# Second layer of a graph network: products scattered by destination, the edge matrix applied once per node, three fetched tiles per group

### Which function is being tuned?

```python
def _L1_gnn_ref(v, e, edge_index, enet_w, enet_b, root, bias, gamma, beta):
    src, dst = (edge_index[0], edge_index[1])
    w = (e @ enet_w.T + enet_b).reshape(-1, IN_V, OUT_V)
    msg = jnp.einsum('ei,eio->eo', v[src], w)
    summed = jax.ops.segment_sum(msg, dst, num_segments=n)
    cnt = jax.ops.segment_sum(jnp.ones((msg.shape[0],), v.dtype), dst, num_segments=n)
    out = summed / jnp.clip(cnt, 1.0)[:, None]
    out = out + v @ root + bias
    mu = out.mean(axis=0)
    var = out.var(axis=0)
    out = gamma * (out - mu) * jax.lax.rsqrt(var + EPS) + beta
    return jnp.where(out >= 0, out, SLOPE * out)
...
h = jnp.maximum(_layernorm(x, axis=-1), 0.0)
x = x + _L1_gnn_ref(h, edge_attr_4, edge_index, L1_gnn_enet_w, ...)
```

### What was edited?

In the second layer each edge's source vector (16 values) is multiplied by its 4 attributes and kept beside them, 80 products per edge. These are scaled, split into two fp16 parts (ScalarE the high one, VectorE the low one) and scattered into an 80-row window of the node sums. After the last group one matmul per block of nodes with the 80 x 16 matrix `wz` gives the layer's sums. The transposes, the block-diagonal products and the messages of this layer are gone. Three tiles per group are fetched in place of four, five are gathered, and the products have four buffers in place of two.

```diff
     NP = GT - ND
     ND0 = (3, 2)
     MORE = tuple(GT // 2 - n for n in ND0)
+    ND1 = 3
     T = 816
     NG = T // GT
     EC = GT * 128
...
         jd = work[:, 7 * T:8 * T]
         src_i = work[:, 7 * T:8 * T].bitcast(i32)
         rd = work[:, 0:T]
-        sums_w = work[0:2 * F, 0:WIDTH]
+        sums_w = work[0:K1 * F, 0:WIDTH]
         tab_w = work[0:2 * F, WIDTH:WIDTH + WIDTH // 2].bitcast(fp16)
         outer = work[0:ROWS, :].rearrange("p (j u v) -> p j u v", u=F, v=F)
         stage = sb("stage", [128, 2, 7 * 128], fp16)
...
         bd_y1 = sb("bd_y1", [128, GT, K1 * F])
         bd_y2 = sb("bd_y2", [128, GT, K2 * F])
         wt = sb("wt", [128, 2, F])
+        wz = sb("wz", [K1 * F, F])
         bias = {n: sb("b_" + n, [ROWS, a.shape[0]]) for n, a in
                 dict(e1=fe_b1, e3=fe_b3, x1=fx_b1, x2=fx_b2, x3=fx_b3, c=c_bias, g=gamma, be=beta,
                      o=b_out).items()}
...
                    .rearrange("p (t s q f) -> p t s q f", t=GT, s=2, f=F) for b in range(2)]
         win = [sb(f"win{b}", [128, 2 * F], fp16) for b in range(2)]
         P9 = 2 * F - 2 * HID
-        ohm = [sb(f"ohm{b}", [128, GT, SPAN4], fp16) for b in range(2)]
+        PK = GT * K1 * F
+        ohm_all = sb("ohm", [128, 2 * GT * SPAN4], fp16)
+        ohm = [ohm_all[:, b * GT * SPAN4:(b + 1) * GT * SPAN4].rearrange("p (t m) -> p t m", m=SPAN4)
+               for b in range(2)]
+        prod = [ohm_all[:, 2 * k * PK:2 * (k + 1) * PK].bitcast(fp32).rearrange("p (t k i) -> p t k i", k=K1, i=F)
+                for k in range(4)]
+        prod_hl = [[ohm_all[:, (8 + 2 * k + p) * PK:(9 + 2 * k + p) * PK].rearrange("p (t c) -> p t c", c=K1 * F)
+                    for p in range(2)] for k in range(4)]
+        fetched_v = [prod[k][:, :, K1 - 1, :] for k in range(4)]
 
         bank = [ctx.enter_context(nc.psum_tensor(f"bank{i}", [128, 512], fp32)) for i in range(8)]
         acc = bank[4:6]
...
                 load(bd_e[HID * t:HID * (t + 1), t, :], fe_W2)
                 load(bd_e[GT * HID:GT * HID + 1, t, :], fe_b2.rearrange("(z n) -> z n", z=1))
             load(wt[:, :, :], w_tp.rearrange("(h p) w -> p h w", p=128))
+            for k in range(K1 - 1):
+                load(wz[k * F:(k + 1) * F, :], enet_w[:, k * F:(k + 1) * F])
+            load(wz[(K1 - 1) * F:K1 * F, :], enet_b)
 
             def store_array(a):
 
...
                         eng.wait_ge(s_di, q * DENSE_PER_ROUND + (DENSE_PER_ROUND + 1))
                         base = q * NG + NG
                         skewed(eng, [(0, load_by(base, ND0)), (0, load_x(base)), (2, load_m(base))])
-                    skewed(eng, [(0, load_by(L1_BASE, (ND, ND))), (2, load_m(L1_BASE))])
+                    skewed(eng, [(0, load_by(L1_BASE, (ND1, ND1))), (2, load_m(L1_BASE))])
                     skewed(eng, [(0, load_x(L1_BASE))])
                     skewed(eng, [(0, load_x(L2_BASE))])
                 else:
...
                     ins.then_inc(s_sp, 1)
                 skewed(eng, [(0, spread_group)])
 
-            def fetches(base, tab, dst, used, nd):
+            def fetches(base, tab, dst, used, nd, landed):
 
                 def fetch_group(g, b, pair):
-                    wait_reuse(eng, used, base, g, 1)
+                    slot = slot_of(b, pair) % len(dst)
+                    wait_reuse(eng, used, base, g, 1, len(dst) if b or len(dst) == 2 else len(dst) - 1)
                     at = rows[pair[1]]
                     if not b:
 
...
 
                     eng.tensor_tensor(spare[b][:, :], ones[0:1, 0:1], ones[0:1, 0:1], ALU.mult)
                     for t in range(nd[b]):
-                        eng.indirect_dma_start(dst[b][:, t, :], None, tab[:, :],
+                        eng.indirect_dma_start(dst[slot][:, t, :], None, tab[:, :],
                                                bass.IndirectOffsetOnAxis(at[:, b, t:t + 1], 0)) \
-                           .then_inc(s_gd[b], 16)
+                           .then_inc(landed[slot], 16)
                 skewed(eng, [(0, fetch_group)])
 
             def main(windows):
...
                     eng.wait_ge(s_srci, 1)
                     with eng.Fori(0, ROUNDS) as r:
                         eng.wait_ge(s_tw, r * 16 + 16)
-                        fetches(r * NG, tabB_dram, g1, s_in, ND0)
+                        fetches(r * NG, tabB_dram, g1, s_in, ND0, s_gd)
                     eng.wait_ge(s_tw, (ROUNDS + 1) * 16)
-                    fetches(L1_BASE, tabH_dram, gx, s_tr, (ND, ND))
+                    fetches(L1_BASE, tabH_dram, fetched_v, s_lo, (ND1, ND1), s_gv)
                 else:
                     with eng.Fori(0, ROUNDS) as r:
                         spreads(r * NG, r * NG, q7d, Q7, 2 * HID)
...
                                                     oh[1][b][:, c, at * 128:(at + 1) * 128], view[:, p, c, :, :],
                                                     start=(c == 0 and p == 0), stop=(c == 1 and p == 1))
                         mm.then_inc(s_gat, 4 * per_bank // NP)
+                return gather_group
+
+            def source_gathers(base):
+                view = tabH[:, :, :, :].rearrange("p k (h c) f -> p k c h f", c=2)
+
+                def gather_group(g, b, pair):
+                    eng.wait_ge(s_oh[1], base + g + 1)
+                    wait_reuse(eng, s_red, base, g, 4)
+                    for at in range(GT - ND1):
+                        to = (bank[2 * b], bank[2 * b + 1], ybank[b])[at // 2]
+                        for c in range(2):
+                            for p in range(2):
+                                mm = eng.matmul(to[:, (at % 2) * HI * F:(at % 2 + 1) * HI * F],
+                                                oh[1][b][:, c, at * 128:(at + 1) * 128], view[:, p, c, :, :],
+                                                start=(c == 0 and p == 0), stop=(c == 1 and p == 1))
+                        if at % 2 or at == GT - ND1 - 1:
+                            mm.then_inc(s_gat, (2, 1, 1)[at // 2])
                 return gather_group
 
             def lead(to, fresh=True):
...
                     mm.then_inc(s_sc, 1)
                 return scatter_group
 
+            def product_scatters(base, lbase):
+                m = K1 * F
+
+                def scatter_group(g, b, pair):
+                    k = slot_of(b, pair)
+                    eng.wait_ge(s_lm[k], loads_by(lbase, g, k))
+                    eng.wait_ge(s_lo, base + g + 1)
+                    if not b:
+                        wait_reuse(eng, s_ac, base, g, 1, 3)
+                    lead(acc[pair[1]], not b)
+                    for t in range(GT):
+                        for p in range(2):
+                            mm = eng.matmul(acc[pair[1]][0:m, 0:WIN], prod_hl[k][p][:, t, :], ohm8[k][:, t, :],
+                                            start=b == 0 and t == 0 and p == 0,
+                                            stop=b == 1 and t == GT - 1 and p == 1)
+                    mm.then_inc(s_sc, 1)
+                return scatter_group
+
+            def product_sums(done):
+
+                eng.wait_ge(s_ac, done)
+                for j in range(BLOCKS):
+                    mm = eng.matmul(bank[2][0:ROWS, j * F:(j + 1) * F], sums_w[:, j * ROWS:(j + 1) * ROWS], wz[:, :],
+                                    start=True, stop=True)
+                mm.then_inc(s_at, 1)
+
             def window_table(k, tab, f):
 
                 for c in range(4):
...
                                            ident[0:Q7 * F, 0:Q7 * F])
                 mm.then_inc(s_at, 1)
 
-            def turns(base, cols, src, ready, per, bank_free, fetched=False, to=ybank):
+            def turns(base, cols, src, ready, per, bank_free, to=ybank):
                 def turn_group(g, b, pair):
                     eng.wait_ge(ready, (base + g + 1) * per)
-                    if fetched:
-                        eng.wait_ge(s_gd[b], fetched_by(base, g, b))
                     bank_free(g)
                     eng.transpose(to[b][0:cols, 384:512], src(b), ident[:, :]).then_inc(s_tr, 1)
                 return turn_group
...
                         message_round(r, None)
 
                 eng.wait_ge(s_tab, ROUNDS + 1)
-                skewed(eng, [(0, rest_gathers(L1_BASE, tabH, 2, lambda b: (2 * b, 2 * b + 1)) if windows else
-                              gathers(L1_BASE, (tabH,), 2, (0,), L1_BASE)),
-                             (1, turns(L1_BASE, 128, turn16, s_red, 4, y_read(0, 2), windows)),
-                             (3, window_scatters(L1_BASE, 0, 2 * F, LOADS_1) if windows else
-                              scatters(L1_BASE, L1_BASE, Q4 * 2 * F, SPAN4)),
-                             (1, y_of(L1_BASE, 0, bd_y1, K1, 4))])
-                if windows:
-                    window_sums(L1_BASE + NG, 2 * F)
-                else:
+                if windows:
+                    skewed(eng, [(3, product_scatters(L1_BASE, LOADS_1)), (0, source_gathers(L1_BASE))])
```

(112 more changed lines are left out.)

### What did one profiled run look like?

The page is one execution under the profiler, slowest core; times in us unless marked ns, Lnnn a source line. Parts: engine busy times, 40 slices in busy tenths (PEclk is TensorE's granted clock), DMA queues, the critical chain, the costliest instruction groups (busy, mean ns, idle before and its releaser), DMA issues. The chain is left out here.

```text
span 3339.4 us, 91383 instructions
## 1 busy us (share of the span) xinstructions
PE 2675.7 (80%) x26869; PEld 2064.4 (62%) x26870; DVE 2431.1 (73%) x6623; ACT 895.7 (27%) x2869; POOL 1655.7 (50%) x2047
## 2 busy tenths in 40 slices
PE   0488888688887788885777777679999999799997
PEld 0466777577776677774555555456666666566666
DVE  3688888455554555555666666679999998899995
ACT  0266566322222222221111111122222222111111
POOL 2366666276764567764766676435555555000000
PEclk9878777687998779997888889789999999899997
DMA  6355555344543445541222222100000000011110
GB/s 74 80 153 153 152 154 155 74 112 107 121 118 78 92 106 120 120 113 35 50 49 50 49 50 49 34 18 20 22 20 20 22 20 18 26 31 31 31 31 7
DMA packets 303123, 231.10 MB, mean 69 GB/s; under 512 B 107212, under 2 KB 289996, under 8 KB 303052
## 3 DMA queue, kind: packets, MB, share of 16 engines
q1 hardware_dynamic: 251700, 222.59, 23.3%
q0 software_dynamic: 38560, 7.06, 4.9%
q10 hardware_dynamic: 12792, 0.55, 0.4%
HBM read 201.91 MB, written 28.11 MB: 69 GB/s over the span
## 5 line engine op out<-in xcount | busy, mean ns | idle before, releaser
L604 POOL DMA_INDIRECT g<-table_b,rows x765 | 773.8, 1012 | 209.6 <-issue 209.3
L857 PE MATMUL bank<-ohm,ohY 128*112 128x456 f16 x3264 | 670.8, 358 | 33.1 <-DVE ohY L1538 30.2
L857 PEld LDWEIGHTS bank<-ohm,ohY 128*112 128x112 f16 x3264 | 415.1, 130 | 244.2 <-DVE ohY L1538 32.4
L582 POOL TENSOR_TENSOR ohY<-parts,q7d 128x896 f16<-128x896 f16 x204 | 344.6, 1710 | 349.5 <-DVE parts L1528 349.5
L1550 DVE TENSOR_SCALAR ohm<-iota_m,m4s 128x456 f16<-128x456 f16 x1632 | 441.0, 422 | 21.2 <-PE bank L857 18.6
L604 POOL DMA_INDIRECT gx<-table_h,rows x408 | 391.6, 960 | 116.4 <-issue 115.8
L750 PE MATMUL bank<-tabB,ohY 128*128 128x126 f16 x4896 | 428.5, 249 | 5.7 <-DVE ohY L1434 3.6
L917 PE MATMUL bank<-bd_y,tT 128*128 128x288 f32 (+1 forms) x1224 | 400.5, 467 | 4.0 <-ACT tT L1093 3.8
L1511 DVE TENSOR_TENSOR yw<-bank,ea 128x256 f32<-128x256 f32 x612 | 244.8, 423 | 217.8 <-ACT yw L1143 203.7
L750 PEld LDWEIGHTS bank<-tabB,ohY 128*128 128x128 f16 x4896 | 365.4, 109 | 44.9 <-issue 21.5
L1514 DVE TENSOR_REDUCE msg<-yw 128x128 f32<-128x640 f32 (+1 forms) x204 | 342.8, 1681 | 7.0
(11 more groups left out here) (249 smaller groups left out, 3685.6 us busy)
## 6 DMA issues: line engine op xcount, KB each, us to landing
ohX<-onehots_x SPq DMA_DIRECT2D x408, 128.0 KB
ohX<-onehots_m SPq DMA_DIRECT2D x306, 128.0 KB
bcX<-rel_dst SPq DMA_DIRECT2D x102, 256.0 KB
bcY<-lo_src SPq DMA_DIRECT2D x103, 171.0 KB
bcY<-lo_src SPq DMA_DIRECT2D x103, 142.5 KB
onehots_x<-ohX SPq DMA_DIRECT2D x102, 128.0 KB
onehots_m<-ohX SPq DMA_DIRECT2D x102, 128.0 KB
g<-table_b,rows POOLq DMA_INDIRECT x765
```

Of the source, the lines that this page charges most:

```text
L582: ins = eng.tensor_tensor(spread7[b][:, :, p, :, :], parts[b][:, :, p * F:(p + 1) * F].unsqueeze(2).broadcast_to([128, GT, Q7, F]), q7s[:, ...
L604: eng.indirect_dma_start(dst[b][:, t, :], None, tab[:, :], bass.IndirectOffsetOnAxis(at[:, b, t:t + 1], 0)) \
L857: mm = eng.matmul(acc[p][0:Q7 * F, 0:SPAN7], spread7[b][:, t, p, :, :].rearrange("p q f -> p (q f)"), ohm[b][:, t, 0:SPAN7], start=first a ...
```

### What were the times without the change?

| what | value |
|---|---|
| time, median of 3 (lowest to highest) | 3315.16 us (3314.28 to 3328.69) |
| profiled execution: its time, its span | 3341.52 us, 3339.4 us |
| busy TensorE matmul | 2675.7 us (80%) |
| busy TensorE weight load | 2064.4 us (62%) |
| busy VectorE | 2431.1 us (73%) |
| busy ScalarE | 895.7 us (27%) |
| busy GpSimd | 1655.7 us (50%) |
| mean granted clock of TensorE | 0.89 |

### Faster or slower?

The kernel now needs 4.4% less time.

The changed kernel takes 3167.32 us (median; 3166.56 to 3192.57) against 3317.61 us (3314.28 to 3328.69) for the kernel before: a ratio of 0.956, 95% interval 0.9507 to 0.9612, about 150 us less. Its profiled execution took 3167.71 us.

What follows compares the result with a forecast made beforehand. The prediction took GpSimd's four fetches to bound the second layer at 5.95 us per group; with three engines level near 4.1, it took 4.35, so 102 x 1.6 = 163 us less: 3153 us, 8 in 10 between 3112 and 3200.

Steps and rivals of the forecast that it cites:

- GpSimd sets the pace: Old second-layer loop: GpSimd limits the 5.95 us group, with 5.00 us of fetches and gaps plus 0.32 of small operations.
- With four product buffers the fetch is no longer tied to the transpose: New second-layer loop: four product buffers free the fetch from waiting for the transpose, 0.44 us at the row copy before.
- The sums of the new loop: New second-layer loop, per group: GpSimd 4.07 us, TensorE 4.1, VectorE 4.03 and small waits, all level; 4.35 us taken.
- The gain: Second layer: 102 groups at 1.6 us less each, 163 us, all of it counting in the whole time.
- shorter end of the stage: Second layer's two ends: its end gets shorter and its start longer, which about cancel.
- The risk named: New second-layer loop: product, copy, low part and next fetch close into a loop, 6.2 us per group, 3340 us; slower 0.02.

### Why was the prediction right about the time and wrong about the cause?

**The main cause.** The second layer was held by a closed ring through three engines: select, transpose, copy, fp32 products, bias copy, multiply and reduction, and the select of the next group behind them in VectorE's program. A lap took 5.57 us at the higher TensorE clock and 6.87 us in a lap whose products ran at the lower one, 5.95 in the mean, while no engine was busy for more than 72%. That it was the ring is shown by the old kernel with only VectorE's order changed, so that the select no longer stands behind the multiply and reduction: 3273.19 us against 3323.32 (ratio 0.9833, 0.9788 to 0.9879). The change has no transpose and no fp32 product between a select and the next, so the ring is gone; and it issues three fetches, so that GpSimd's 4.18 us per group fit within the new loop's 4.25. Both parts are needed. Three fetches with the old ring took 3341.96 us against 3331.67 of the kernel before (ratio 1.0022, 0.9974 to 1.007). The new arithmetic with four fetches took 3296.9 us (0.9902, 0.9864 to 0.9939). Both together took 3167.32 us (0.956). The second layer was 648.6 us before, 644.5 and 620.1 with one part alone, and 485.1 with both. TensorE's granted clock rose as well, from 0.90 to 0.99 in the loop. No run holds it fixed, but at the higher level throughout the old lap would still be 5.57 us, so of the 1.70 us that a group became shorter the clock can account for 0.38 at most (an estimate from the two kinds of laps).

| kernel | second layer, us | what holds it |
|---|---|---|
| before | 648.6 | ring, 5.95 us per group |
| old, three fetches | 644.5 | ring |
| old, VectorE's order changed | 590.4 | four fetches, 5.33 us |
| old, order changed, three fetches | 468.7 | VectorE, 96% busy |
| new, four fetches | 620.1 | four fetches, 5.56 us |
| new, three fetches (the change) | 485.1 | VectorE, 4.25 us; GpSimd, 4.18, just below |
| new, two fetches | 479.9 | VectorE |

**"GpSimd sets the pace" (of the old loop).** This step failed. It was read from 5.0 us of fetches, 0.32 of small operations and a short wait for the transpose. But where GpSimd waits for the transpose it has finished before its buffer is free, and the transpose was late by the ring. When one of four fetches was taken out of the old kernel, the saved time turned up as a longer wait: 92.3 and 67.9 us in 500, where the old kernel had 36.7 and 13.3. The row that told the cause was VectorE's: 149 us in 500 until ScalarE's bias copy, which stood behind TensorE's product, which stood behind VectorE's own select.

**"With four product buffers the fetch is no longer tied to the transpose."** The untying held in part: in the new kernel GpSimd hardly waits, 4.7 and 0.6 us in 400. But the number of buffers was not tried by itself, so its share is open. The transpose mattered not to the fetch first but as a step of VectorE's ring.

**The sums of the new loop.** VectorE was put at 4.03 us and its waits, GpSimd at 4.07 and TensorE at 4.1, and the loop at 4.35. Measured were 4.25 for the loop. VectorE's rows add up to 3.95, with 0.70 for the product (0.69 forecast) and 0.88 for the low part (0.83). GpSimd came to 4.18, as a fetch took 1.04 us in place of 0.96. TensorE was mis-sized: the 16 scatter matmuls took 1.11 us (1.5 forecast) and the gathers 2.12 (2.43 forecast). A gather matmul took 106 ns at the granted clock of 0.99, after 122 ns at 0.90 before; with four fetches in the new kernel it took 146 ns at 0.81. TensorE came to about 3.4 us per group with the small leading matmul, and so was no third engine level with the other two.

**The gain.** The forecast was 102 x 1.6 = 163 us, and the stage gave 163.5, but the whole time fell by 150 us from median to median; the profile of before was an execution 24 us above its median. The near exact agreement of the stage is partly luck: with 5.95 and 4.25 us per group the loop alone gives 102 x 1.70 = 173 us, and some 10 us were lost at its two ends, which the forecast let cancel. The "shorter end of the stage" was wrong. From VectorE's last addition to the node sums to the end of the stage it was 20.4 us before and 27.1 after, since VectorE now waits 11.1 us for the 28 matmuls with the small matrix (56 fp32 passes in the trace), where it waited 3.3 us for the transposes of the sums. Before, then after:

```profile
2158.77 0.48 DVE L1574 TENSOR_SCALAR W<-bank,sc 114x256 f32<-114x256 f32 x1 [3.29 <-PE bank L830]
```

```profile
1988.76 0.68 DVE L1819 TENSOR_SCALAR S<-bank,sc 114x448 f32<-114x448 f32 x1 [11.10 <-PE bank L867]
```

**The risk named**, a ring of product, copy, low part and next fetch at 6.2 us, did not come true. VectorE's wait for ScalarE's copy is 18.1 us in 89 groups, 0.2 us each.

**How the gain might have been had more cheaply.** In the old kernel, changing only the order of VectorE's steps gave 50 us (3273.19 us, ratio 0.9833). With three fetches besides, and without gathering the tile left out, it took 3163.08 us, and its second layer 468.7 us. The tile's gather would cost VectorE, its limit, 33.3/88 = 0.38 us for the select and some 0.05 for wider one-hots, 102 x 0.43 = 44 us; so the old arithmetic in the new order with all its work would take about 510 us for the stage, against 485. This is an estimate and was not run: it would leave the new arithmetic about 25 us of the 163.

**Busy shares and gaps.** In the old loop the matmuls were busy for 72% of the time, GpSimd for 70% and VectorE for 68%, and relieving GpSimd of a quarter of its fetches changed nothing (ratio 1.0022). The Trainium skill, "Perfetto Trace Analysis", section "Identifying the Most-Contended Engine", says to take the engine with the highest occupancy and improve it first, and not to judge TensorE's headroom by the busy time of its matmuls. By that rule it would be GpSimd, as the prediction had it, and this case's runs disagree. What led to the ring were VectorE's gaps: they ended with ScalarE, ScalarE's with TensorE and TensorE's with VectorE's own select. The same page, section "Optimization Strategy", says to find the gaps on the engine and the semaphore and instruction that end them; here the trace agrees.

### What carries over to other kernels?

Where no engine of a pipelined loop is near full, follow one gap back from engine to engine until it comes back to where it began; if it does, the period may be the length of that lap, and then taking work from an engine outside of it buys nothing, as here. A run that opens the ring by another order of the steps on the engine that closes it tests this, and here it cost one line. Then look again, as the next limit stands close behind: here a part that was worth 4 us in the stage with the ring closed was worth 122 us with it open.

### What did the runs show of the hardware beyond what was expected?

**Fetches that began during VectorE's low part or product took longer.** An indirect fetch occupied GpSimd for 957 ns in the mean before and 1043 after. In the changed kernel's timeline the long ones begin while the low part runs, which reads two tensors from SBUF:

```profile
1800.71 0.86 DVE L1615 SCALAR_TENSOR_TENSOR ohm<-ohm,sc 128x640 f16<-128x640 f32 x1
...
1800.98 1.42 POOL L619 DMA_INDIRECT ohm<-table_h,rows  x1 [0.30 <-issue]
...
1804.79 0.88 DVE L1615 SCALAR_TENSOR_TENSOR ohm<-ohm,sc 128x640 f16<-128x640 f32 x1 [0.38 <-ACT ohm L1214]
...
1805.28 1.20 POOL L619 DMA_INDIRECT ohm<-table_h,rows  x1 [0.30 <-issue]
```

From 1600 to 1900 us, 71 of 212 fetches began during a low part. They took 1.20 us in the mean, the other 141 took 0.96. What counts is how much of the low part was still to come: 0.15 to 0.18 us left went with fetches of 0.97 to 1.00 us, 0.37 to 0.39 with 1.19 to 1.21, and 0.59 to 0.61 with 1.42. The product also reads two tensors from SBUF. No fetch began during it here, but in the kernel with four fetches 22 did, and most of them follow the same line, as this one, which began with 0.56 us of the product left:

```profile
1817.52 0.69 DVE L1608 TENSOR_TENSOR ohm<-ohm,ea 128x512 f32<-128x512 f32 x1 [2.50 <-DMA ohm<-table_h,rows]
...
1817.65 1.38 POOL L619 DMA_INDIRECT ohm<-table_h,rows  x1 [0.30 <-issue]
```

A fetch that began within some 0.04 us of the start of either operation wasn't longer, 0.94 or 0.95 us. The Trainium skill, "GPSIMD Engine Reference", section "Key points", says that GpSimd shares its SBUF interfaces with VectorE and contends with instructions with two SBUF inputs. The trace agrees for both operations. No run isolated it, so the interface as the cause is not shown, only the times that go together.

**The message rounds vary with the granted clock.** Their code is the same in all these kernels, yet the stage after them began at 1503.5 us in one profile and at 1536.1 us in another. In the view by windows of 650 to 1080 us, a stretch of the rounds, the granted clock stands ahead of the last two columns. First the kernel with two fetches (1503.5), then the old one with three (1536.1):

```profile
650.00:1080.00 430.00, 347.98 (x5290) 300.80 (x5291) 241.32 (x707) 107.78 (x367) 276.48 (x408) 0.92 0.46 109
```

```profile
650.00:1080.00 430.00, 362.83 (x5204) 315.05 (x5204) 232.08 (x669) 103.04 (x360) 276.01 (x408) 0.86 0.44 105
```

It was 0.92 in the shorter and 0.86 in the longer. This stretch alone doesn't order all profiles: the changed kernel (0.92) and the old one with new order and three fetches (0.86) both began the stage at 1519.4 us. From 600 to 1500 us the clock does: 0.90 for a start at 1503.5 us, 0.89 at 1513.4 and 1519.4, 0.87 at 1519.4, 1521.7 and 1527.0, 0.86 at 1529.5 and 0.85 at 1536.1. That the clock is the cause isn't shown, only that the two go together. With differences of some ten us between whole executions, a stage's own length is the better measure of a change in it.
